# Writing the block-diagonal query operand by DMA instead of by mask multiplications

### What is the reference?

```python
q, k, v = (x @ W + b for each of Wq, Wk, Wv), reshaped to (B, S, 16, 8)
scores = einsum('bqhd,bkhd->bhqk', q, k) / sqrt(8)
scores = where(abs(i - j) <= 16, scores, -inf)
x = layernorm(x + softmax(scores) @ v @ Wo + bo)
x = layernorm(x + moe(x))      # 8 experts, silu(x W1) * (x W2) W3, top 2
```

### Which lines change?

`q3` and the mask multiplications of all three engines go. `qx` has three unit buffers in place of two, zeroed once by GpSimd, and the block index is its innermost axis. Each head's rows of each term go straight from DRAM into their place: 4 heads x 3 terms are 12 DMAs per unit, where 3 DMAs loaded `q3` for two units. SyncE issues them, but for head 3 of unit 0, which ScalarE issues along with the k loads of batch 0. The q projection reads its tokens in the new order, so that what lies in DRAM has the block index innermost too. TensorE waits once per unit instead of once per half. The number that readers of zeroed tiles wait for goes from 19 to 22.

```diff
+QBUF = 3
+ZERO = 22
-        q3 = sb("q3", [KR, NG, S], FP16, actx)
-        qx = sb("qx", [KR, 2, NG, UB, HG * QB], FP16, actx)
+        qx = sb("qx", [KR, QBUF, NG, HG * QB, UB], FP16, actx)
...
-        def expand_aps(u, half, h):
-            first = (u % 2) * UB + 4 * half
-            src = q3[:, :, first * QB:(first + 4) * QB].rearrange("p g (b q) -> p g b q", q=QB)
-            return src, qx[:, u % 2, :, 4 * half:4 * half + 4, h * QB:(h + 1) * QB]
+        def qx_block(u, g, blk):
+            return qx[:, u % QBUF, g, :, blk]
+
+        def qx_read(queue, u, h):
+            b, half = divmod(u, 2)
+            for term in range(NTERM):
+                first = 32 * term + HD * h
+                src = parts[b, 0, term].rearrange("(g h r) t -> h r g t", g=NG, h=HG)[h, :, :, half * UT:(half + 1) * UT]
+                to = qx[first:first + HD, u % QBUF, :, h * QB:(h + 1) * QB, :].rearrange("r g q b -> r g (q b)")
+                queue.dma_start(to, src).then_inc(qx_in[u % QBUF], 16)
...
+            def q_read(u):
+                for part in range(2):
+                    sp.wait_ge(parts_out[0][part], 16 * (u // 2 + 1))
+                if u >= QBUF:
+                    sp.wait_ge(t_filled, 4 * (u - QBUF + 1))
+                else:
+                    sp.wait_ge(zeroed, ZERO)
+                for h in range(HG):
+                    qx_read(sp, u, h)
...
-            parts_read(0, 0)
-            parts_read(0, 1)
+            for part in range(2):
+                sp.wait_ge(parts_out[0][part], 16)
+            sp.wait_ge(zeroed, ZERO)
+            for h in (0, 1, 2):
+                qx_read(sp, 0, h)
...
             w_load(0)
+            q_read(1)
             x_load(2)
             x_load(3)
             for n in range(1, 3 * E):
...
-                    parts_read(b, 1)
-                    parts_read(b, 0)
+                    k_read(b)
+                    q_read(2 * b)
...
+                if n % 7 == 4 and n // 7 + 1 < B:
+                    q_read(2 * (n // 7 + 1) + 1)
...
+            for i in range(QBUF):
+                gp.memset(qx[:, i].rearrange("p g c b -> p (g c b)").bitcast(F32), 0.0).then_inc(zeroed, 1)
...
-                for h in HEADS[half]["gp"]:
-                    gp.tensor_scalar(dst, src, small[0:KR, SM_ROW + h:SM_ROW + h + 1], 1.0, ALU.mult, ALU.mult).then_inc(qx_gp, 1)
-                for h in HEADS[half]["act"]:
-                    act.activation(dst, src, ACT.Copy, scale=small[0:KR, SM_ROW + h:SM_ROW + h + 1]).then_inc(qx_act, 1)
-                for h in HEADS[half]["ve"]:
-                    ve.tensor_scalar(dst, src, small[0:KR, SM_ROW + h:SM_ROW + h + 1], None, ALU.mult).then_inc(qx_ve, 1)
...
+            act.wait_ge(zeroed, ZERO)
+            qx_read(act, 0, 3)
+            for part in range(2):
+                act.wait_ge(parts_out[1][part], 16)
+            for term in range(NTERM):
+                src = parts[0, 1, term].rearrange("(g r) t -> r g t", g=NG)
+                act.dma_start(k3[32 * term:32 * term + 32, 0, :, HALF:HALF + S], src).then_inc(k3_in, 16)
...
-                if j % 2 == 0:
-                    for done, at in expanded(u, j // 2):
-                        pe.wait_ge(done, at)
                 if j == 0:
+                    pe.wait_ge(qx_in[u % QBUF], 16 * NTERM * HG * (u // QBUF + 1))
-                        mm = pe.matmul(bank[:, c:c + KW], qx[:, u % 2, g, 2 * j + s, :],
+                        mm = pe.matmul(bank[:, c:c + KW], qx_block(u, g, 2 * j + s),
-                                       k3[:, b % 2, g, key:key + KW], qx[:, u % 2, g, blk, :],
+                                       k3[:, b % 2, g, key:key + KW], qx_block(u, g, blk),
...
+                    if what == "q":
+                        xh, xl = (t.rearrange("p (u b q) -> p u q b", u=2, q=QB) for t in (xh, xl))
```

More of the change, by code:

```diff
@@ L57 @@
 LOW_P_GP = [n for n in range(SPU * (NU - 1)) if n % SPU != 3]
-HEADS = [{"ve": [0], "act": [2], "gp": [1, 3]}, {"ve": [0], "act": [1, 2], "gp": [3]}]
+QBUF = 3
+ZERO = 22
 SPLIT_ACT = 8
@@ L257, in layer_kernel @@
         qk_hi_done = sem("qk_hi_done")
-        q3_in, k3_in = sem("q3_in"), sem("k3_in")
+        k3_in = sem("k3_in")
+        qx_in = [sem(f"qx_in{i}") for i in range(QBUF)]
         parts_out = [[sem(f"{c}_{part}_out") for part in ("high", "low")] for c in "qk"]
-        qx_ve, qx_act, qx_gp = sem("qx_ve"), sem("qx_act"), sem("qx_gp")
         vx_hi_done = sem("vx_hi_done")
@@ L286, in layer_kernel @@
         block = ctx.enter_context(nc.Block())
[L288 to L292, removed]
-        def expand_aps(u, half, h):
-            first = (u % 2) * UB + 4 * half
-            src = q3[:, :, first * QB:(first + 4) * QB].rearrange("p g (b q) -> p g b q", q=QB)
-            return src, qx[:, u % 2, :, 4 * half:4 * half + 4, h * QB:(h + 1) * QB]
-        def expanded(u, half):
-            count_of = lambda engine: sum(len(heads[engine]) for heads in (HEADS * (u + 1))[:2 * u + half + 1])
-            return [(done, count_of(engine)) for engine, done in (("ve", qx_ve), ("act", qx_act), ("gp", qx_gp))]
+        def qx_block(u, g, blk):
[7 more added lines that the diff above has]
+                queue.dma_start(to, src).then_inc(qx_in[u % QBUF], 16)
         def low_p(engine, n):
@@ L336, in parts_write, with k_read @@
                                  t[:, i, :].unsqueeze(1).to_broadcast([P, copies, S])).then_inc(parts_out[i][part], 16)
-            def parts_read(b, i):
+            def k_read(b):
                 for part in range(2):
[L341 to L346, removed]
+                    sp.wait_ge(parts_out[1][part], 16 * (b + 1))
+                if b >= 2:
                     sp.wait_ge(s_filled, 8 * (b - 1))
@@ L349, in parts_read @@
                 for term in range(NTERM):
[L350 to L353, removed]
+                    to = k3[32 * term:32 * term + 32, b % 2, :, HALF:HALF + S]
+                    src = parts[b, 1, term].rearrange("(g r) t -> r g t", g=NG)
+                    sp.dma_start(to, src).then_inc(k3_in, 16)
+            def q_read(u):
[7 more added lines that the diff above has]
+                    qx_read(sp, u, h)
             def w_load(n):
@@ L426, in _ @@
             gp.wait_ge(half_in, 16)
-            gp.wait_ge(zeroed, 19)
+            gp.wait_ge(zeroed, ZERO)
             for i in range(2):
@@ L457, in link @@
                 gp.wait_ge(gp_chain, steps[0])
-            def expand(u, half):
-                expand_wait(gp, u, half)
-                for h in HEADS[half]["gp"]:
-                    src, dst = expand_aps(u, half, h)
-                    gp.tensor_scalar(dst, src, small[0:KR, SM_ROW + h:SM_ROW + h + 1], 1.0, ALU.mult, ALU.mult).then_inc(qx_gp, 1)
             def table(at, i):
@@ L506, in add_bias @@
                 gp.tensor_tensor(xb, xb, rows[:, 0:D].unsqueeze(1).to_broadcast([P, TR, D]), ALU.add).then_inc(bo_added, 1)
-            expand(0, 0)
-            expand(0, 1)
             gp.wait_ge(rows_in, 16)
@@ L530, in _ @@
                         to_send += [(i, t, k) for t in range(GROUPS[i][1]) for k in range(2)]
-                if s < SPU * (NU - 1) and s % SPU >= 2:
-                    expand(s // SPU + 1, s % SPU - 2)
                 now = 1 if s < SPU * NU else 2 if s < SPU * (NU + 1) else SENDS_LAST[min(s - SPU * (NU + 1), 4)]
@@ L583, in prepare @@
                     act.wait_ge(spare_filled, count(what, i))
-                    act.wait_ge(zeroed, 19)
+                    act.wait_ge(zeroed, ZERO)
                     v = mb((what, i))[:, :].rearrange("p (a c) -> p a c", c=32)
@@ L594, in w_high @@
                 act.activation(w_hi[:, e, cols], w_raw[:, e, cols], ACT.Copy).then_inc(w_hi_done, 1)
-            def expand(u, half):
-                expand_wait(act, u, half)
-                for h in HEADS[half]["act"]:
-                    src, dst = expand_aps(u, half, h)
-                    act.activation(dst, src, ACT.Copy, scale=small[0:KR, SM_ROW + h:SM_ROW + h + 1]).then_inc(qx_act, 1)
             act.wait_ge(wp_in, 16)
@@ L606, in _ @@
                 prepare(what, 0)
-            expand(0, 0)
-            expand(0, 1)
+            for part in range(2):
+                act.wait_ge(parts_out[0][part], 16)
+            act.wait_ge(zeroed, ZERO)
+            qx_read(act, 0, 3)
+            for part in range(2):
+                act.wait_ge(parts_out[1][part], 16)
+            for term in range(NTERM):
+                src = parts[0, 1, term].rearrange("(g r) t -> r g t", g=NG)
+                act.dma_start(k3[32 * term:32 * term + 32, 0, :, HALF:HALF + S], src).then_inc(k3_in, 16)
             for s in range(STEPS):
@@ L727, in prepare @@
                     ins.then_inc(spare_free, 1)
-            def expand(u, half):
-                expand_wait(ve, u, half)
-                for h in HEADS[half]["ve"]:
-                    src, dst = expand_aps(u, half, h)
```

(5 more changed lines are left out.)

### Where does the old version spend its time?

One profiled execution on the slowest core, in us unless ns is written; L12 is line 12 of the kernel. 1 busy time (PEld: TensorE's weight loads), 2 busy tenths in 40 slices (PEclk: granted clock), 3 DMA queues, 4 the chain that ended last, 5 costly groups with the idle time before them and its releaser, 6 DMA issues.

```text
span 289.0 us, 5352 instructions
## 1 busy us (share of the span) xinstructions
PE 177.8 (62%) x1808; PEld 141.0 (49%) x1808; DVE 200.4 (69%) x574; ACT 137.4 (48%) x290; POOL 173.9 (60%) x235
## 2 busy tenths in 40 slices
PE   1358969698896978689474042002499999991000
PEld 0034746475664856458364042002389999981000
DVE  1237497979999799997975564852957677781282
ACT  3136479658465754747442110940145666650034
POOL 7153377475596945969468776889901444347282
PEclk9999568859577565857555555555759999997555
DMA  6487789584013840000001000104000222001744
GB/s 181 153 202 210 229 246 335 172 228 137 2 57 113 241 140 2 10 11 31 9 21 37 20 29 28 37 28 98 5 0 3 71 54 57 27 23 41 200 111 130
DMA packets 31242, 26.96 MB, mean 93 GB/s; under 512 B 2544, under 2 KB 27888, under 8 KB 31088
## 3 DMA queue, kind: packets, MB, share of 16 engines
q1 hardware_dynamic: 27312, 22.13, 26.5%
q0 software_dynamic: 1792, 3.44, 3.7%
q10 hardware_dynamic: 2112, 1.05, 1.2%
HBM read 16.89 MB, written 11.06 MB: 97 GB/s over the span
## 4 chain that ended last, share of the span: by engine, by line
DVE 32%; issue 23%; POOL 20%; PE 14%; DMA 6%; ACT 3%; SPq 1%; POOLq 0%; ACTq 0%; DVEq 0%
POOL returned L548 8%; POOL dispatched L498 5%; DVE nmax L823 4%; DVE ret L889 3%; DVE vx_lo L726 3%; DVE nmax L828 2%; DVE o L756 2%; PE s_bank L964 2%; PE s_bank L958 2%; PE t_bank L984 2%; POOL rstd L521 2%; DMA y<-returned 2%; DMA half<-c_half 2%; PE t_bank L979 1%; DVE qk_lo L719 1%
## 5 line engine op out<-in xcount | busy, mean ns | idle before, releaser
L548 POOL DMA_INDIRECT returned<-ye,ret x24 | 22.6, 941 | 34.9 <-DVE ye L898 29.7
L616 ACT ACTIVATE p<-t_bank 128x512 f32<-128x512 f32 x32 | 19.0, 593 | 27.6 <-PE t_bank L984 27.4
L310 POOL TENSOR_TENSOR p_lo<-p,p_hi 128x512 f16<-128x512 f32 x21 | 24.3, 1161 | 12.3 <-ACT p_hi L617 11.7
L446 POOL TENSOR_TENSOR o_lo<-o,o_hi 128x256 f16<-128x256 f32 x32 | 23.1, 721 | 13.9 <-ACT o_hi L567 13.8
L663 ACT ACTIVATE gate<-s_bank 128x320 f32<-128x320 f32 x32 | 14.0, 437 | 24.0 <-PE t_bank L1126 24.0
L823 DVE TENSOR_REDUCE nmax<-s_bank 128x8 f32<-128x512 f32 x32 | 21.6, 678 | 4.9 <-PE s_bank L964 4.9
L567 ACT ACTIVATE o_hi<-o 128x256 f16<-128x256 f32 x32 | 13.3, 416 | 24.6 <-DVE o L756 20.2
L908 DVE TENSOR_TENSOR h<-gate,t_bank 128x320 f32<-128x320 f32 x32 | 15.4, 483 | 13.4 <-ACT gate L663 13.4
L463 POOL TENSOR_SCALAR qx<-q,f32c 96x512 f16<-96x512 f16 x24 | 16.6, 699 | 10.2 <-DMA q<-qk_parts 10.0
L1001 PE MATMUL o_bank<-vx_hi,p_hi 128*128 128x66 f16 x128 | 21.4, 232 | 1.7 <-DVE p_lo L310 1.5
L958 PE MATMUL s_bank<-half 32*128 32x512 bf16 x32 | 15.7, 490 | 10.0 <-POOL qx L463 8.8
(11 more groups left out here) (159 smaller groups left out, 672.0 us busy)
## 6 DMA issues: line engine op xcount, KB each, us to landing
w_raw<-W SPq DMA_DIRECT2D x24, 256.0 KB, 5.5
qk_parts<-qk_hi SPq DMA_DIRECT2D x8, 256.0 KB, 2.1
returned<-zero SPq DMA_DIRECT2D x1, 2048.0 KB, 13.2
y<-returned SPq DMA_DIRECT2D x8, 256.0 KB, 4.6
q<-qk_parts SPq DMA_DIRECT2D x12, 128.0 KB, 2.7
k<-qk_parts SPq DMA_DIRECT2D x12, 128.0 KB
dispatched<-c_disp SPq DMA_DIRECT2D x1, 1300.0 KB, 7.0
xe<-dispatched SPq DMA_DIRECT2D x8, 130.0 KB, 2.3
```

The costliest lines, as they stand in the source:

```text
L310: engine.tensor_tensor(p_lo[:, n % 2, :], p32[:, n % 2, :], p_hi[:, n % 2, :], ALU.subtract).then_inc(p_lo_done[n % 2], 1)
L446: gp.tensor_tensor(o_lo[:, j].rearrange("p s (g c) -> p s g c", g=NG), o32[:, n % 2, :].rearrange("p (g s c) -> p s g c", g=NG, s=2), o_hi ...
L548: gp.indirect_dma_start(back, bass.IndirectOffsetOnAxis(ap=ret[0:n, e % 4, j:j + 1], axis=0), ye[0:n, e % 2, j, :], None).then_inc(returne ...
```

### What were the times without the change?

| what | before |
|---|---|
| time, median of 3 (lowest to highest) | 291.05 us (289.77 to 291.83) |
| the profiled execution's own span | 289.0 us |
| VectorE (DVE) busy | 200.4 us, 69% |
| TensorE (PE) busy | 177.8 us, 62% |
| GpSimd (POOL) busy | 173.9 us, 60% |
| ScalarE (ACT) busy | 137.4 us, 48% |
| chain that ended last | DVE 32%, issue 23%, POOL 20%, PE 14%, DMA 6% |
| q loads from DRAM, issue to landing, median | 2.7 us |
| the 2 MB of zeros written to DRAM, issue to landing | 13.2 us |
| scores of unit 3 begin (timeline, L958) | 52.88 us |
| L828 (DVE copy), pieces on the chain from 60 to 100 us and later | 0.19 to 1.89 us |

### What did the forecast say?

The prediction took VectorE to set the pace in the attention stage (busy 19.05 of 20 us). Relief of 8 us against 5.5 us of queue time and latency gave about -2.5 us: 288.5 us, range 280 to 301.

### What happened to the run time?

The edit cost 2.4% of the run time.

The changed kernel takes 297.88 us (median of 4, 296.66 to 298.27) against 290.84 us: 1.0244 of the time before, 95% interval 1.0207 to 1.0282. The profiled execution spans 294.6 us.

The account below looks back on a forecast made before the run.

Parts of the forecast that it names:

- the sum: Whole kernel: -8 us of relief in the attention stage plus 5.5 us of queue time and latency, about -2.5 us.
- the delivery: SyncE's q loads, now twelve per unit: later scores cost 1 us at unit 0, 2.5 at unit 2, 2 at unit 3.
- the strongest way to the other side: Query operand columns 16 bytes apart: 30 ns longer per read makes TensorE the limit, about 302 us; slower by over 1%: 0.35.
- VectorE's relief: Attention stage: 16 mask multiplications of 0.344 us removed, 5.5 us, plus 2.5 us by estimate with GpSimd freer.
- the credit: VectorE in the attention stage: another 2.5 us gained by estimate with GpSimd freer, from the copy at L828.
- The copy that had taken up to 1.89 us: VectorE's copy at L828: up to 1.89 us where 0.19 was also seen, grounds for the estimated 2.5 us.
- the loss put at unit 2: q loads start near 32.7, land near 40.5 us, where scores began at 38.04: 2.5 us lost.
- the one at unit 3: q loads queue behind 2 MB of zeros and may miss their start at 52.88 us: 2 us lost.
- later units are read ahead in time: q loads of units after unit 3 arrive before they are needed, so no loss was charged.

### Why was the prediction wrong?

The forecast was 288.5 us, most likely a small gain, and the range ended at 301. The kernel took 297.88 us, slower by 2.4%.

**The main cause** is that TensorE reads two operands at a stride. Successive columns of the query operand lie 16 bytes apart once the block index is innermost, and the q projection reads tokens 64 bytes apart to write them in that order. With both reads made contiguous and every DMA and wait kept, the kernel took 288.32 us: the strided reads cost 9.6 us, more than the whole loss of 7. The scores' reads alone made contiguous gave 292.74 us, the projection's alone 291.59, so each of the two weighs and neither is the main part. How the 9.6 us divide between slower reads and TensorE's level was not separated: in the three traces with a strided projection (the changed kernel, the scores alone contiguous, and four blocks innermost in place of eight) the scores first ran at TensorE's 2.4 GHz level at 51 us or later, in the three with a contiguous one (the kernel before, both reads contiguous, the projection alone) at about 25 us.

**The step that failed** is the sum, which held only the mask multiplications and the delivery and charged TensorE nothing. The stride of the query operand stood beside it as the strongest way to the other side, at 30 ns for each of 512 reads and 302 us; it had the mechanism of this half of the cost right. On the chain of the changed kernel eight matmuls that stream the operand take 1.04 us instead of 0.58, 57 ns more each, and eight with it as weights 0.64 instead of 0.54, 13 ns more each, both against TensorE at the lower of its two levels (1.2 and 2.4 GHz). Over 32 steps that is 18 us of work, above the 15 us assumed. The time rose by less than that work: TensorE had 20 us of gaps between 20 and 135 us, and they filled up (95.29 us busy before, 113.47 after). The projection's new token order was in the diff and was priced nowhere; its three matmuls went from 0.21 to 0.43 us each to 0.85, once in each of four batches, and the first time delays the first copy of q by 1.3 us.

The Trainium skill, page "SBUF — State Buffer", section "Door 1: The DMA port swizzle", says that SBUF is read in lines of 16 bytes and that full speed needs at least two accesses to a line. The traces agree in part. With four blocks innermost in place of eight the float16 columns lie 8 bytes apart, two to a line; at the 1.2 GHz level eight matmuls took 0.59 us against 0.58 contiguous, but at 2.4 GHz 0.57 against 0.36, so two accesses to a line did not give full speed there. 16 bytes apart they took 1.02 to 1.04 us at either level. The same passage gives 8 two-byte elements, which is 16 bytes, as the distance that is still free; here it was not, and the measurement decides. That lines of memory are the mechanism inside the engine was not measured, only that the cost grows between the two strides.

**VectorE's relief** was credited with 5.5 us of removed work and 2.5 us of less blocking. With the strided reads out of the way VectorE's busy time is 195.2 us instead of 200.4, so the removed work shows and the credit does not. The copy that had taken up to 1.89 us did get shorter, from 7.0 to 4.0 us over eight copies between 17 and 140 us, but the multiplication that masks the reciprocals grew from 407 to 542 ns, from 10.6 to 14.1 us in the same stretch. That line, before and in the run with contiguous reads:

```profile
L746 DVE TENSOR_TENSOR rmask<-rden,f32c 128x32 f32<-128x32 f32 x26 | 10.6, 407 | 0.7
L739 DVE TENSOR_TENSOR rmask<-rden,f32c 128x32 f32<-128x32 f32 x26 | 14.1, 542 | 0.7
```

Why it grew was not tested.

**The delivery** was forecast to cost 5.5 us: 1 us at unit 0, 2.5 at unit 2, 2 at unit 3. With contiguous reads the scores of the first five units all start as soon as their loads have landed (0.24 us after for unit 0, 0.09 us after for units 1 to 4), so there the delivery sets the start. Against the kernel before, unit 0's scores are 0.27 us late (17.92 against 17.65 us), unit 1's 0.48 (27.39 against 26.91), unit 2's not at all (37.81 against 38.04), unit 3's 2.1 (55.00 against 52.88) and unit 4's 1.3 (69.98 against 68.72). So the loss put at unit 2 did not come, the one at unit 3 came in the size forecast (SyncE issued those loads from 48.84 us, behind the zeros and three weight loads), and that later units are read ahead in time did not hold for unit 4. The step behind unit 3's first is on time against the kernel before (57.30 against 57.53 us), but the 2.77 us that TensorE stood idle there lie on the chain of that run; what it would have gained without them was not tested. In the changed kernel only unit 0 waited for its loads, since TensorE came later to the others. One issue took 0.34 us, not the 0.43 us of the larger loads. The 1.4 us that the changed kernel loses before its first scores are mostly the projection's: ScalarE's first copy of q starts 1.3 us late, and with both reads contiguous 1.1 us of the 1.4 come back.

**The sum without TensorE**, -2.5 us, met the 288.32 - 290.89 = -2.6 us of the run with contiguous reads (interval 1.5 to 3.7 us of gain), but its parts are not confirmed: the 2.5 us of credit did not show, one loss did not come and two others that were not forecast did. That the total met is luck as far as these runs show. That run begins its last scores 3.2 us earlier than the kernel before (131.13 against 134.34 us), and its profiled span is 1.8 us shorter (287.2 against 289.0).

### What carries over to other kernels?

When a layout is changed to suit the writer, price every reader: list each matmul whose weights or moving operand gets a new stride, the producers that now read in another order among them, and take the cost from one matmul at that stride. An engine with gaps absorbs part of such work and then sets the pace, so relief on the old bottleneck is worth only what lies between the two. If an innermost axis is wanted for longer DMA packets, a shorter one may cost less: with four blocks innermost instead of eight, eight matmuls took 0.59 us against 0.58 contiguous at TensorE's 1.2 GHz level and 0.57 against 0.36 at 2.4 GHz, where eight blocks took over 1 us at both.

### What did the runs show of the hardware?

How long a strided read took did not depend on TensorE's level. In the changed kernel eight strided matmuls took 1.04 us at 39 us, where matmuls of 128 columns stood 0.11 us apart (the 1.2 GHz level), and 1.02 us at 56 us, where they stood 0.06 us apart (the 2.4 GHz level); the contiguous eight took 0.58 and 0.36 us at the two. At 16 bytes such a read takes the gain of the higher level away altogether, and at 8 bytes nearly so: the eight took 0.59 us at the lower and 0.57 us at the higher level.

The granted clock alone did not tell which level ran: from 20 to 40 us it was 1.00 in the changed kernel, and the matmuls at 36.64 us were 0.11 us apart, the 1.2 GHz level. In the three traces with a strided projection the scores first ran at the 2.4 GHz level at 51, about 60 and 72 us, with TensorE busy nearly all the time since the first scores; in the three with a contiguous projection they did so at 24.7 to 25.1 us. Each is one profiled execution, and why the rise came later was not tested.
